# One block for the second layer's norm, projections, splits and attention, with splits read from PSUM

### What is the reference?

```python
def _L1_attn_ref(x, mask, Wq, bq, Wk, bk, Wv, bv, Wo, bo, embK, embV):
    idx = _rel_idx(seq_len)          # clip(k - q, -64, 64) + 64
    rk = embK[idx]
    rv = embV[idx]
    q = proj(Wq, bq)                 # x @ W.T + b, by heads
    k = proj(Wk, bk)
    v = proj(Wv, bv)
    logits = jnp.einsum('bhqd,bhkd->bhqk', q, k) + jnp.einsum('bhqd,qkd->bhqk', q, rk)
    w = jax.nn.softmax(logits, axis=-1)
    out = jnp.einsum('bhqk,bhkd->bhqd', w, v) + jnp.einsum('bhqk,qkd->bhqd', w, rv)
    return out.transpose(0, 2, 1, 3).reshape(nb, seq_len, NH * DK) @ Wo.T + bo

def _L1_ffn_ref(x, ln_gamma, ln_beta, fc1_q, fc1_scales, fc1_bias, fc2_q, fc2_scales, fc2_bias):
    residual = x
    mu = jnp.mean(x, axis=-1, keepdims=True)
    var = jnp.mean(jnp.square(x - mu), axis=-1, keepdims=True)
    h = (x - mu) * jax.lax.rsqrt(var + EPS) * ln_gamma + ln_beta
    y = jax.nn.silu(h.reshape(-1, H) @ w1 + fc1_bias)
    z = y @ w2 + fc2_bias
    return residual + 0.5 * z.reshape(residual.shape)

xn = _layernorm(x, axis=-1)
s = _L1_attn_ref(xn, ...)
g = _silu(_L1_ffn_ref(xn, ...))
x = x + s * g
```

### Which lines change?

- The three blocks become one. The parts, the split's remainder, the value bias and the raw values live in buffers that the attention uses later (windows, band, bandT, out_parts, bias[1]).
- The float32 copies of q and k go away: ScalarE makes the high part from PSUM, VectorE makes the remainder from PSUM in one operation, by halves of 512 columns. One k projection serves both k sides.
- The variance of the feed-forward norm is worked out from that of the first norm; its statistics go away.
- The values with their biases are made by GpSimd from a copy of PSUM, and so is the addition of the output bias to xn.
- The embedding table is stored by 3 DMAs where there were 9. Head 0's bias rows are stored and loaded by halves, and head 0's four chores are mixed with the expansions; those of heads 1 and 2 are made in steps 0 to 3, over two banks.

```diff
--- before.py
+++ after.py
@@ -296,15 +298,46 @@
...
+        rstd2 = c.sb(ctx, f"{tag}_ffn_rstd2", [P, NT], F32)
+        k_bias = c.sb(ctx, f"{tag}_k_bias", [P, 2], F32)
+        emb_diff = c.sb(ctx, f"{tag}_emb_diff", [DH, 1], F32)
+        flat_windows = [x[:, :, :].rearrange("p u x -> p (u x)") for x in windows]
+        rests = [flat_windows[0][:, 0:S], flat_windows[0][:, S:2 * S], flat_windows[0][:, S:2 * S]]
+        part_homes = [flat_windows[1], flat_windows[2], band[:, :, :].rearrange("p u x -> p (u x)")]
+        parts = [x.bitcast(BF16)[:, 0:NPART * S].rearrange("p (n s) -> p n s", n=NPART) for x in part_homes]
+        small = [x[:, :, :].rearrange("p t q -> p (t q)") for x in bandT]
+        emb_band, emb_rest = small[0][0:DH, 0:BAND], small[0][0:DH, BAND:2 * BAND]
+        emb_parts = small[1].bitcast(BF16)[0:DH, 0:NPART * BAND].rearrange("p (n x) -> p n x", n=NPART)
+        v_bias = out_parts[0][:, 0:3 * P].rearrange("p (m d) -> p m d", m=3)
+        v_raw = bias[1][:, :, :].rearrange("p u x -> p (u x)")[:, 0:N]
...
@@ -367,14 +405,14 @@
...
                 if kind == "bias" and n < UT - 1:
-                    head = 2 if x == n else None
+                    head = None
...
@@ -384,8 +422,23 @@
...
+        def chore_bank(kind, head, x):
+
+            return out_bank if kind == "bias" and head < 3 and x % 2 else side_bank
+
+        def bias_count(head):
+
+            return 16 * (head // NB + 1)
+
         @block.sync
         def _(sp):
+            def store_parts(side):
+                dram = drams[side]
+                for part, step in enumerate((high_made, middle_made, low_made)):
+                    sp.wait_ge(step, NC * (side + 1))
+                    dst = dram[:, part, :, :] if side == 0 else dram[:, part, :]
+                    sp.dma_start(dst, parts[side][:, part, :]).then_inc(parts_stored, 16)
...
@@ -398,16 +451,29 @@
...
+            def store_half(half):
+                us = slice(4 * half, 4 * half + 4)
+                sp.wait_ge(side_freed, used("bias", 0, 2 * half + 1))
+                sp.dma_start(rel["bias_rows"][0][:, us, :], bias_rows[0][:, us, :]).then_inc((half_stored, bias_stored)[half], 16)
+
+            def skew_half(half):
+                us = slice(4 * half, 4 * half + 4)
+                sp.wait_ge((half_stored, bias_stored)[half], 16)
+                sp.dma_start(bias[0][:, us, :], rel["bias_skewed"][0][:, us, :]).then_inc((half_loaded, bias_loaded[0])[half], 16)
...
             def skew_bias(head):
                 j = head % NB
                 after(sp, biased, UT * (head - NB + 1))
                 sp.wait_ge(bias_stored, 16 * (head + 1))
+                if head == 1:
+                    sp.wait_ge(v_kept, 3 * NC)
                 sp.dma_start(bias[j][:, :, :], rel["bias_skewed"][head % 2]).then_inc(bias_loaded[j], 16)
...
@@ -428,13 +494,23 @@
...
+            sp.wait_ge(emb_step, 4)
+            for n in range(NPART):
+                sp.dma_start(embk_rows[n * PART_ROWS:(n + 1) * PART_ROWS, :], emb_parts).then_inc(emb_stored, 16)
+            store_parts(0)
+            sp.wait_ge(parts_stored, 16 * NPART)
             query(0)
+            store_parts(1)
+            store_half(0)
+            store_half(1)
+            store_parts(2)
+            skew_half(0)
+            skew_half(1)
+            sp.wait_ge(parts_stored, 16 * NPART * 3)
+            keys(0)
             query(1)
-            keys(0)
+            keys(1)
             query(2)
-            store_bias(0)
-            keys(1)
-            skew_bias(0)
             store_bias(1)
             skew_bias(1)
...
@@ -490,20 +566,40 @@
...
-            for k in [k for pair in zip(k_first, k_last) for k in pair]:
+            ones_rows = [k for pair in zip(k_first, k_last) for k in pair]
+            nc.gpsimd.memset(rel["embv"][:, :, :], 0.0).then_inc(zeroed, 1)
+            pool.wait_ge(zeroed, 1)
+            for k in ones_rows[:3]:
+                nc.gpsimd.memset(k[2 * QUAD:FULL, :], 1.0).then_inc(k_ones, 1)
+            pool.wait_ge(row_normed, NT)
+            for k in ones_rows[3:]:
                 nc.gpsimd.memset(k[2 * QUAD:FULL, :], 1.0).then_inc(k_ones, 1)
             pool.wait_ge(k_ones, 2 * NKS)
+            pool.wait_ge(low_made, 3 * NC)
+            pool.wait_ge(row_turned, NC)
+            pool.wait_ge(ffn_normed, NT)
+            nc.gpsimd.tensor_tensor(c.xn[:, :, :], c.xn[:, :, :], rows_bias(ffn["b2"], NT), ALU.add).then_inc(ffn_based, 1)
+            pool.wait_ge(parts_stored, 16 * NPART * 3)
             for j in range(NW):
...
+            pool.wait_ge(v_raw_kept, NC)
+            pool.wait_ge(table_made, 10)
+            for m in range(3):
+                for g in range(NC):
+                    nc.gpsimd.tensor_tensor(
+                        values_of(vh, m, g), v_raw[:, g * CH:(g + 1) * CH].rearrange("p (t h d) -> p t h d", t=4, h=H),
+                        v_bias[:, m, :].rearrange("p (z h d) -> p z h d", z=1, h=H).broadcast_to([P, 4, H, DH]),
+                        ALU.add).then_inc(v_kept, 1)
...
             pool.wait_ge(none_made, 1)
+            pool.wait_ge(v_kept, 3 * NC)
...
@@ -646,13 +746,38 @@
...
-            for x in range(8):
-                chore("bias", x // 4, x % 4)
+            nc.tensor.transpose(side_bank[0:DH, 0:P], w["l1_embk"][:, :], c.ident[:, :]).then_inc(emb_turned, 1)
             for g in range(NC):
-                ffn_turn(g)
+                pe.wait_ge(row_normed, 4 * (g + 1))
+                for x in range(4):
+                    last = nc.tensor.transpose(row_bank[g][:, x * P:(x + 1) * P], c.xn[:, 4 * g + x, :], c.ident[:, :])
+                last.then_inc(row_turned, 1)
+            for side, name in enumerate(("l1_q", "l1_k")):
+                for g in range(NC):
+                    pe.wait_ge(row_kept, g + 1)
+                    nc.tensor.matmul(proj_bank[NC * side + g], wT[name], c.xnT[:, g * CH:(g + 1) * CH], start=True, stop=True)\
+                        .then_inc(made, 1)
             for g in range(NC):
-                for m in range(FK):
-                    ffn_expand(g, m)
+                for x in range(4):
+                    t = 4 * g + x
+                    last = nc.tensor.matmul(proj_bank[2 * NC + g][:, x * P:(x + 1) * P], c.xnT[:, t * P:(t + 1) * P], wT["l1_v"],
+                                            start=True, stop=True)
+                last.then_inc(made, 1)
+            ffn_turn(0)
+            pe.wait_ge(v_raw_kept, NC)
+            ffn_turn(1)
+            pe.wait_ge(table_made, 1)
+            pe.wait_ge(rest_made, NC)
+            chore("bias", 0, 0)
+            chore("bias", 0, 1)
+            ffn_expand(0, 0)
+            chore("bias", 0, 2)
+            ffn_expand(0, 1)
+            chore("bias", 0, 3)
+            ffn_expand(0, 2)
+            ffn_expand(0, 3)
+            for m in range(FK):
+                ffn_expand(1, m)
             pe.wait_ge(ffn_turn_kept, NC)
...
@@ -661,8 +786,13 @@
...
+                if n == 1:
+                    pe.wait_ge(ffn_up_kept, FK * NC)
...
+                if 0 <= n < 4:
+                    for x in range(2 * n, 2 * n + 2):
+                        chore("bias", 1 + x // 4, x % 4)
...
@@ -714,31 +849,90 @@
...
+            def normalise():
...
+            def second_variance():
+
+                nc.vector.tensor_tensor(rstd2[:, :], rstd[:, :], rstd[:, :], ALU.mult).then_inc(inverted, 1)
+                dve.wait_ge(inverted, 2)
+                nc.vector.tensor_tensor(rstd2[:, :], rstd2[:, :], mv[:, :, 1], ALU.mult).then_inc(inverted, 1)
+                dve.wait_ge(inverted, 3)
+                nc.vector.tensor_scalar(rstd2[:, :], rstd2[:, :], EPS, None, ALU.add).then_inc(var, 1)
+
+            def tables():
...
+
+            def value_tables():
...
+            def split_half(side, g):
+                n, cols = NC * side + g, slice(g * CH, (g + 1) * CH)
+                bank, column = (proj_bank[g], w["l1_bq"][:, 0:1]) if side == 0 else (proj_bank[NC + g], k_bias[:, side - 1:side])
+                high, middle, low = [parts[side][:, part, cols] for part in range(NPART)]
+                side_rest = rests[side][:, cols]
+                dve.wait_ge(high_made, n + 1)
+                if side == 2:
+                    dve.wait_ge(low_made, n - 1)
+                nc.vector.scalar_tensor_tensor(side_rest, bank, column, high, ALU.add, ALU.subtract).then_inc(rest_made, 1)
+                dve.wait_ge(rest_made, n + 1)
+                nc.vector.tensor_copy(middle, side_rest).then_inc(middle_made, 1)
+                dve.wait_ge(middle_made, n + 1)
+                nc.vector.tensor_tensor(low, side_rest, middle, ALU.subtract).then_inc(low_made, 1)
...
             def ffn_norm():
+                dve.wait_ge(root, 2)
+                nc.vector.reciprocal(rstd2[:, :], rstd2[:, :]).then_inc(inverted, 1)
+                dve.wait_ge(inverted, 4)
                 for t in range(NT):
```

(166 more changed lines are left out.)

115 lines of the change are left out of this document (46 added, 69 removed).

### What does the profiler show before the change?

How to read it: one execution, slowest core, us unless ns; L and a number is a source line. 1 busy time by engine, 2 the same in 40 slices (tenths; PEclk the granted TensorE clock), 3 DMA queues, 4 the chain that set the end, 5 groups by cost and what they waited for, 6 DMA issues and landing times. The chain is left out here.

```text
span 882.7 us, 18633 instructions; the slowest of 8 cores (874.6 to 882.7 us)
## 1 busy us (share of the span) xinstructions
PE 793.5 (90%) x7013; PEld 466.0 (53%) x7013; DVE 620.5 (70%) x1073; ACT 587.1 (67%) x1151; POOL 192.1 (22%) x380
## 2 busy tenths in 40 slices
PE   4799999999995279899999999999994998999998
PEld 2453333333333126566566566666653676777777
DVE  3577888788706828487777687878715575799885
ACT  4657877787783364588888688887762565555553
POOL 1540000000000220000101010001102214677764
PEclk9899999999997677599999899999997999999999
DMA  2212345444100365678899787889320003222210
GB/s 68 88 54 66 115 119 148 147 147 132 51 11 1 131 206 163 195 208 241 251 255 245 224 236 217 247 254 256 104 67 25 10 26 93 55 56 57 57 46 7
DMA packets 117084, 112.06 MB, mean 127 GB/s; under 512 B 20596, under 2 KB 104612, under 8 KB 116996
## 3 DMA queue, kind: packets, MB, share of 16 engines
q1 hardware_dynamic: 112884, 109.63, 43.1%
q10 hardware_dynamic: 4112, 1.25, 0.7%
HBM read 64.71 MB, written 45.91 MB: 125 GB/s over the span
## 5 line engine op out<-in xcount | busy, mean ns | idle before, releaser
L1242 DVE TENSOR_REDUCE l_att_negmax<-psum 128x1 f32<-128x1024 f32 x128 | 156.6, 1224 | 46.3 <-PE psum L1150 46.2
L1298 ACT ACTIVATE l_att_probsT<-psum 128x512 f32<-128x512 f32 x256 | 148.7, 597 | 39.7 <-PE psum L1172 38.0
L690 DVE TENSOR_REDUCE l_att_negmax<-psum 128x1 f32<-128x1024 f32 x128 | 156.7, 1224 | 4.4
L688 DVE TENSOR_TENSOR psum<-psum,l_att_bias 128x256 f32<-128x256 f32 (+1 forms) x128 | 52.3, 409 | 81.7 <-PE psum L529 81.6
L762 ACT ACTIVATE l_att_probsT<-psum 128x512 f32<-128x512 f32 x156 | 93.1, 600 | 21.1 <-PE psum L550 17.6
L1172 PE MATMUL psum<-l_att_qb,l_att_kb 75*128 75x512 bf16 x256 | 97.5, 384 | 0.5 <-ACT l_att_probsT L1298 0.3
L1188 PE MATMUL psum<-l_att_probsT,l_att_v 128*32 128x256 f32 x1024 | 81.6, 391 | 0.3 <-issue 0.2
L1150 PE MATMUL psum<-l_att_ka,l_att_qa 72*128 72x512 bf16 x256 | 76.6, 380 | 0.6 <-ACT l_h L975 0.6
L545 PE MATMUL psum<-ident,l_att_windows 128*128 128x128 f32 x352 | 69.4, 287 | 3.9 <-DMA l_att_q<-l_att_max_rows 2.5
L2720 ACT ACTIVATE l_probs<-psum,l_negmax 128x1024 f32<-128x1024 f32 x32 | 35.6, 1113 | 52.7 <-DVE l_negmax L2525 52.7
L774 ACT ACTIVATE l_att_windows<-psum,l_att_negmax 128x256 f32<-128x256 f32 (+1 forms) x128 | 58.8, 460 | 11.4 <-DVE l_att_negmax L690 11.3
(11 more groups left out here) (429 smaller groups left out, 1587.1 us busy)
## 6 DMA issues: line engine op xcount, KB each, us to landing
l_bias_scratch<-l_att_bias_rows SPq DMA_DIRECT2D x16, 1024.0 KB, 11.1
l_att_bias<-l_bias_scratch SPq DMA_DIRECT2D x16, 1024.0 KB, 10.3
l_band_scratch<-l_att_windows SPq DMA_DIRECT2D x32, 512.0 KB, 6.5
l_att_band<-l_band_scratch SPq DMA_DIRECT2D x16, 1024.0 KB, 7.3
l_bias_scratch<-l_fill SPq DMA_DIRECT2D x8, 384.0 KB
l_band_scratch<-l_fill SPq DMA_DIRECT2D x8, 384.0 KB
l_att_qa<-l_q_dram SPq DMA_DIRECT2D x16, 144.0 KB
l_att_ka<-l_k_dram SPq DMA_DIRECT2D x16, 144.0 KB
```

The costliest lines, as they stand in the source:

```text
L688: nc.vector.tensor_tensor(flat[:, w0:w1], flat[:, w0:w1], bias[head % NB][:, u, x0:x0 + w1 - w0], ALU.add).then_inc(biased, 1)
L690: nc.vector.tensor_reduce(negmax[head % 2][:, u:u + 1], flat, AX.X, ALU.max, negate=True).then_inc(maxed, 1)
L1242: nc.vector.tensor_reduce(negmax[j][:, u:u + 1], score_bank[s % 2].rearrange("p a n -> p (a n)"), AX.X, ALU.max, negate=True).then_inc(max ...
L1298: nc.scalar.activation(probsT[s % NP][:, h * CH:(h + 1) * CH], turned_bank[h], ACT.Exp).then_inc(probs_ready[h], 1)
```

### What were the times without the change?

| what | us |
|---|---|
| median of 3 executions (lowest, highest) | 888.21 (886.83, 896.71) |
| the profiled execution's own time | 884.61 |
| its span on the slowest core | 882.7 |
| busy in the span: PE, DVE, ACT, POOL | 793.5, 620.5, 587.1, 192.1 |
| spans of the eight cores, lowest and highest | 874.6, 882.7 |
| granted TensorE clock, mean of the eight cores, lowest and highest | 0.941, 0.955 |

### Faster or slower?

The kernel now needs 1.3% less time.

The kernel after takes 877.2 us in the median (874.8 to 889.0, 10 executions); the one before, timed beside it, takes 889.5 us (10 executions). The ratio is 0.9865, with a 95% interval of 0.9827 to 0.9903, which is 8.6 to 15.4 us and in the middle 12.0 us. The ratios leave out slow executions: those in which one group of four cores ran over 1% longer than the other at a lower granted clock, or the whole over 1.5% above the kernel's fastest.

A forecast was written before the change was run, and what follows sets the result against it. The prediction took the second layer's serial chain before VectorE's first biased tile as the bound, all later work waiting for it: 888.2 - 17.5 + 1.0 = 871.7 us, given as 871.5, range 862 to 880 us.

The forecast's parts named there:

- 1 us given back: Steps 0 to 1 of attention: four chores of head 1 run there and its bias may come late, costing 1 us.
- the main term: Second layer's opening: VectorE's first biased tile comes at 309 to 311 us against 327.57, a gain of 17.5 us.
- The step that failed: Head 0's keys, issued behind the skewed loads in SyncE's queue, were to land beside the bias, near 309 us.
- two skewed loads: Head 0's bias trip through DRAM: two half trips, each about 5 us a way, were to end near 309 us.
- the first bias rows: Head 0's query parts stored by about 289 us, so bias rows begin at 292 to 294, not beside 306.
- the end of the expansions: TensorE's expansions, mixed with four chores, were to end near 305 us.
- the values on GpSimd: GpSimd's values lie before its first use in attention and were to cost nothing.
- the skipped second statistics: Feed-forward norm: skipping them, like the float32 copies, was counted inside the 17.5 us, not as more.
- The feared way: Shifted start lowers the granted clock: 20 us lost, 891 us; chance of slower by over 1% 0.03.

### Why was the prediction right, and which step of it failed?

The prediction gave 871.5 us, from 862 to 880, by a first attention tile 17.5 us earlier less 1 us given back. The kernel took 877.2 us, 12.0 us less than before. Range and direction held; the main term was 17.5 where 9.9 us were measured. That the time still fell into the range is owed to the range, which reached 8.5 us above the forecast, and not to the term, which was 7.6 us too large.

**Main cause.** The kernel is faster because VectorE's first attention tile comes 42.7 us after the layer's statistics instead of 52.6, on every core within half a us. Of these 9.9 us, 8.8 are still there two heads later and 9.1 at the layer's last tile (347.4 against 356.5 us, medians of cores that there spread by 9 us before and 23 us after). What follows takes 247 us in both kernels. The measured 12.0 us (8.6 to 15.4) agree with that; the remaining 2 us lie inside the interval and are not assigned.

**Where the 9.9 us come from.** Before, three things ended one after the other: splits and values, eight bias chores (a chore makes two tiles of a head's bias rows), the expansions. The change loads head 0's query ahead of the key splits, so that bias rows overlap them, and mixes four of the chores with the expansions. With the query loaded only after all splits, the keys right behind it, and all eight chores ahead of the expansions, the opening, from the statistics to VectorE's first tile, took 48.8 us, and TensorE's chain of chores and expansions ended it; so these two together are worth 6.1 us in the change. The other 3.8 us are what precedes the query and was not taken back in that run: it is issued 25.1 us after the statistics and not 28.2 (medians).

Each of the two is worth more than the 6.1 us suggest. From 48.8 us, mixed chores alone (with the keys still right behind the query) brought the opening to 40.5 us, the early query alone to 41.0, and both together, with the keys loaded ahead of the bias, to 36.7. The change has both and stayed at 42.7 us, because the keys are issued latest in it: 32.8 us after the statistics, against 26.0, 31.7 and 26.5 in those three runs (medians).

**The step that failed: the keys.** The prediction had head 0's keys land beside the bias, near 309 us. They were issued at 308.39 and TensorE got its first scores at 316.75, after 11.10 us of waiting. The last key part was ready at 298.00, but its store stood in SyncE's queue behind that of the second half of the bias rows and was issued at 301.41; the keys in turn stood behind both skewed loads and the wait for that store to land, and from their issue to the first scores another 8.4 us passed. With the store moved ahead of the bias rows' stores, the keys ahead of the skewed loads, and nothing else changed, the opening fell from 42.7 to 36.7 us. That is 6.0 of the 7.6 us by which the term was too large. At the layer's last tile nothing of it was left in that run, at lower clocks (353.5 us after the statistics, against 347.4), so this is shown for the opening alone. The other 1.6 us stay open: in that run the bias came last, and in the kernel after its two skewed loads took 6.6 and 7.2 us from issue to landing, where the prediction had about 5. The Trainium skill's page "DMA: Bandwidth & Descriptors", section "Anatomy of one DMA — SWDGE (gpsimd) path", says that a DMA's semaphore wait happens on the issuing sequencer before dispatch; the trace agrees, as the store of the finished key part was issued 3.4 us late (298.00 to 301.41), behind the one that waited for bias rows.

**Steps that held.** The prediction put the first bias rows at 292 to 294 us (295.06 measured, 1 us late) and the end of the expansions near 305 (305.65). It put the values on GpSimd at no cost in attention; given back to VectorE they cost the opening nothing either (42.4 us, with VectorE idle 14.42 us), so that move alone gained nothing there once the blocks were one. The whole time of that run is too uncertain to say more (ratio to the kernel before 1.0065, 0.9908 to 1.0221).

**A step that was too simple.** The prediction counted the skipped second statistics only as part of the sum. With them back the opening was 1.4 us longer over all cores and 1.8 us on four of them, since the key splits behind them begin 2.9 us later. The loss inside the first steps was put at 1 us; 0.6 us were gone at head 1 and 1.1 at head 2.

**The feared way did not come.** The prediction's way to a slower kernel was a lower granted clock. The mean clock of a core was 0.941 to 0.955 before and 0.938 to 0.959 after.

### What carries over to other kernels?

When two stages are merged, list the transfers of the new opening in the order in which the one issuing queue will reach them, and give each the time at which its own data is ready and the wait ahead of it: the first operand needed must not stand behind a trip for a later one. Test parts of such a change by undoing them one at a time and together, and watch what else the edit moves in the queue. Here two overlaps looked worthless when undone singly (40.5 and 41.0 us against 42.7), because both of those runs also had the keys issued sooner than the change; with the keys in time they were worth 12.1 us together. Where a wait of 11 us ends the stage, work moved off the engine that idles meanwhile gains nothing.

### What did the runs show of the hardware?

VectorE's three additions of 128x128 for the value bias took 2.85 us beside GpSimd's addition over xn, and 0.69 us with GpSimd idle (in the run with the values given back to VectorE). In the kernel after, core 0:

```profile
298.07 2.85 DVE L893 TENSOR_TENSOR l_att_out_parts<-w_l_bv,w_l_ev 128x128 f32<-128x128 f32 x3
...
298.14 2.43 POOL L581 TENSOR_TENSOR xn<-xn,w_l_fc_b 128x1024 f32<-128x1024 f32 x1 [12.59 <-DVE l_att_band L910]
...
309.24 7.34 POOL L592 TENSOR_TENSOR l_vh<-l_att_bias,l_att_out_parts 128x512 f32<-128x512 f32 x6
```

The Trainium skill's page "SBUF — State Buffer", section "SBUF: two separate sides", says that a VectorE instruction with two SBUF inputs and a GpSimd instruction that reads SBUF take a shared port pair in turn, each for the whole instruction; the trace agrees, as VectorE ended 0.35 us behind GpSimd (300.92 against 300.57). Six value additions took GpSimd 7.34 us and VectorE 3.69 us.

A head of eight tiles takes longer at a lower granted clock. With the keys first, core 2 took 21.5 us a head in this stretch, PEclk 0.81, a mean between the two levels of 1.2 and 2.4 GHz (the columns are those of the earlier trace rows):

```profile
372.00:393.00 21.00, 21.00 (x190) 13.36 (x189) 14.83 (x23) 15.38 (x33) 1.59 (x7) 0.81 0.72 221
```

With the change, core 4 had PEclk 1.00 (2.4 GHz) and 18.6 to 18.9 us a head:

```profile
372.00:391.00 19.00, 19.00 (x194) 12.11 (x192) 15.17 (x26) 16.24 (x35) 1.96 (x8) 1.00 0.86 254
```

TensorE was busy throughout both. The same is seen within one core of one execution, core 0 of the kernel after: one head took 25.5 us and another 18.6.

```profile
460.00:485.60 25.60, 23.19 (x199) 14.13 (x193) 15.32 (x25) 16.12 (x35) 2.04 (x9) 0.80 0.77 203
504.20:522.80 18.60, 18.60 (x198) 11.98 (x192) 15.03 (x25) 15.82 (x35) 1.94 (x9) 1.00 0.85 239
```

Core 0 reached the last tile of this layer 361.9 us after the statistics and core 4 at 339.0, though their openings were 42.9 and 42.8: all of the 22.0 us between their spans arose between these two tiles. What sets the clock on a core was not tested.
